# Down products of an FFN in plain fp32 instead of three split products, with the modulation rows of the next layer moved behind the sixth unit

## The edit

The down products become one fp32 matmul each, from the sparse rows and the gated down weights as they are; the copies to high and low halves of both go. The down products wait for each quarter of the sparse rows by itself. The multiply of unit u now waits for the down products of unit u - 2, as h is their operand. The four sums of comparisons become two wide ones, with the third test turned round. The down product of unit 5, then the mod rows and columns, stand behind the loop, ahead of the down products of units 6 and 7. The bounding of the gates moves to GpSimd's part of the attention of layer 1, ahead of the split of Wo. One chain semaphore now serves GpSimd through the whole kernel.

```diff
         wd_in = m.staging[:, 4096:6144]
-        wd = pair("wd", [P, I0 // P, DM])
+        wd = wd_in.rearrange("p (c d) -> p c d", d=DM)
         xn = buf("xn", [P, NT, DM])
         h32 = [buf(f"h32{n}", [P, KD, TOKENS]) for n in range(2)]
         sg, absh = buf("sg", [P, 4, TOKENS]), buf("absh", [P, 4, TOKENS])
         h = [buf(f"h{n}", [P, 4, TOKENS]) for n in range(2)]
-        cx, cy, cz, cs, ct = (buf(n, [P, 2, TOKENS], BF16) for n in ("cx", "cy", "cz", "cs", "ct"))
+        cx, cy, cz = (buf(n, [P, 2, TOKENS], BF16) for n in ("cx", "cy", "cz"))
+        sums = buf("sums", [P, 4, TOKENS], BF16)
         wins = buf("wins", [P, 4, TOKENS], BF16)
-        hs = [pair(f"hs{n}", [P, 4, TOKENS]) for n in range(2)]
-        wmod, cwide, sgn = buf("wmod", [P, KD, 6 * DM]), buf("cwide", [P, KD, P]), buf("sgn", [P, DM])
+        wmod, cwide = buf("wmod", [P, KD, 6 * DM]), buf("cwide", [P, KD, P])
         p_gate, p_up = (ctx.enter_context(nc.psum_tensor(f"ff0_{n}", [P, 4, TOKENS], F32)) for n in ("gate", "up"))
         p_x = [ctx.enter_context(nc.psum_tensor(f"ff0_x{n}", [P, KD, TOKENS], F32)) for n in range(2)]
         p_y = [ctx.enter_context(nc.psum_tensor(f"ff0_y{n}", [P, BANK], F32)) for n in range(2)]
-        wu_hi, wu_ready, wd_gated, wd_hi, wd_ready = (sem(n) for n in ("wu_hi", "wu_ready", "wd_gated", "wd_hi", "wd_ready"))
+        wu_hi, wu_ready, wd_ready = (sem(n) for n in ("wu_hi", "wu_ready", "wd_ready"))
...
                 def down(u):
                     c, half = divmod(u, 2)
                     if u == 0:
-                        pe.wait_ge(wd_ready, 1)
-                    pe.wait_ge(hs_ready, u + 1)
+                        pe.wait_ge(wd_ready, I0 // P)
                     if c and not half:
                         pe.wait_ge(added, 2 * c)
                     for e in range(4):
+                        pe.wait_ge(sparse, 4 * u + e + 1)
                         for n in range(2):
-                            mm = product(pe, p_y[n][:, 0:DM], hs[u % 2][:, e, n * P:(n + 1) * P], wd[:, 2 * e + half, :],
-                                         half == 0 and e == 0, half == 1 and e == 3)
+                            mm = pe.matmul(p_y[n][:, 0:DM], h[u % 2][:, e, n * P:(n + 1) * P], wd[:, 2 * e + half, :],
+                                           start=(half == 0 and e == 0), stop=(half == 1 and e == 3))
                     mm.then_inc(down_mm, 1)
 
...
                     if half and c + 2 < CHUNKS:
                         turn_x(c + 2)
-                    if u == UNITS - 3:
-                        mod_rows(0)
-                    elif u == UNITS - 2:
-                        mod_rows(1)
-                        mod_columns()
-                for u in range(UNITS - 3, UNITS):
+                down(UNITS - 3)
+                mod_rows(0)
+                mod_rows(1)
+                mod_columns()
+                for u in range(UNITS - 2, UNITS):
                     down(u)
...
-                def sparse_hi(u):
-                    act.wait_ge(sparse, 4 * u + 4)
-                    if u >= 2:
-                        act.wait_ge(down_mm, u - 1)
-                    act.activation(hs[u % 2].hi[:, :, :], h[u % 2][:, :, :], ACT.Copy).then_inc(hs_hi, 1)
 
...
                     silu(u)
                     if u in (2, 4):
                         scale_shift(u // 2 + 1)
-                    if u:
-                        sparse_hi(u - 1)
                     magnitude(u)
-                    if u == UNITS - 3:
-                        read_rows()
-                    elif u == UNITS - 2:
-                        read_gates()
-                sparse_hi(UNITS - 1)
+                read_rows()
+                read_gates()
...
                     dve.wait_ge(up_mm, u + 1)
                     if u >= 2:
-                        dve.wait_ge(hs_hi, u - 1)
+                        dve.wait_ge(down_mm, u - 1)
                     dve.tensor_tensor(h[u % 2][:, :, :], sg[:, :, :], p_up[:, :, :], ALU.mult).then_inc(mul_done, 1)
...
                     dve.wait_ge(compared, u * 3 + 3)
-                    dve.tensor_tensor(cs[:, :, :], cx[:, :, :], cy[:, :, :], ALU.add).then_inc(summed, 1)
-                    dve.tensor_tensor(ct[:, :, :], cx[:, :, :], cy[:, 1::-1, :], ALU.add).then_inc(summed, 1)
+                    dve.tensor_tensor(sums[:, 0:2, :], cx[:, :, :], cy[:, :, :], ALU.add).then_inc(summed, 1)
+                    dve.tensor_tensor(sums[:, 2:4, :], cx[:, :, :], cy[:, 1::-1, :], ALU.add).then_inc(summed, 1)
                     dve.wait_ge(summed, u * 2 + 2)
-                    dve.tensor_tensor(wins[:, 0, :], cs[:, 0, :], cz[:, 0, :], ALU.add).then_inc(won, 1)
-                    dve.tensor_tensor(wins[:, 1, :], cs[:, 1, :], cz[:, 0, :], ALU.subtract).then_inc(won, 1)
-                    dve.tensor_tensor(wins[:, 2, :], cz[:, 1, :], ct[:, 0, :], ALU.subtract).then_inc(won, 1)
-                    dve.tensor_tensor(wins[:, 3, :], ct[:, 1, :], cz[:, 1, :], ALU.add).then_inc(won, 1)
-                    dve.wait_ge(won, u * 4 + 4)
-                    for e, (test, bound) in enumerate(((ALU.is_ge, 2.0), (ALU.is_ge, 1.0), (ALU.is_ge, 0.0), (ALU.is_le, 1.0))):
+                    dve.tensor_tensor(wins[:, 0:4:3, :], sums[:, 0:4:3, :], cz[:, :, :], ALU.add).then_inc(won, 1)
+                    dve.tensor_tensor(wins[:, 1:3, :], sums[:, 1:3, :], cz[:, :, :], ALU.subtract).then_inc(won, 1)
+                    dve.wait_ge(won, u * 2 + 2)
+                    for e, (test, bound) in enumerate(((ALU.is_ge, 2.0), (ALU.is_ge, 1.0), (ALU.is_le, 0.0), (ALU.is_le, 1.0))):
                         kept = h[u % 2][:, e, :]
                         dve.scalar_tensor_tensor(out=kept, in0=wins[:, e, :], scalar=bound, in1=kept, op0=test, op1=ALU.mult).then_inc(sparse, 1)
-
-                def sparse_lo(u):
-                    out = hs[u % 2]
-                    dve.wait_ge(hs_hi, u + 1)
-                    dve.tensor_tensor(out.lo[:, :, :], h[u % 2][:, :, :], as_f32(out.hi[:, :, :]), ALU.subtract).then_inc(hs_ready, 1)
...
-                    if u:
-                        sparse_lo(u - 1)
                     if u == UNITS - 1:
                         add(CHUNKS - 2)
                     sparsify(u)
-                sparse_lo(UNITS - 1)
                 stats(CHUNKS - 2)
                 add(CHUNKS - 1)
                 stats(CHUNKS - 1)
 
             @block.gpsimd
             def _(pool):
+                chain = m.pool_chain.on(pool)
                 for k in range(KD):
                     pool.tensor_scalar(cwide[:, k, :], m.ones[:, :], m.csil[:, 1, k:k + 1], 1.0, ALU.mult, ALU.mult).then_inc(c_wide, 1)
                 pool.wait_ge(m.staged, 48)
                 pool.wait_ge(wu_ready, KD)
                 for c in range(I0 // P):
                     rows = wd_in[:, c * DM:(c + 1) * DM]
-                    pool.tensor_tensor(rows, rows, m.gate[:, 0, 1, :], ALU.mult).then_inc(wd_gated, 1)
-                pool.wait_ge(wd_gated, I0 // P)
-                flat = wd("p c d -> p (c d)")
-                pool.tensor_scalar(flat.hi, wd_in, 1.0, 1.0, ALU.mult, ALU.mult).then_inc(wd_hi, 1)
-                pool.wait_ge(wd_hi, 1)
-                pool.tensor_tensor(flat.lo, wd_in, as_f32(flat.hi), ALU.subtract).then_inc(wd_ready, 1)
+                    pool.tensor_tensor(rows, rows, m.gate[:, 0, 1, :], ALU.mult).then_inc(wd_ready, 1)
 
                 for c in (2, 3):
                     pool.wait_ge(hx_hi, c + 1)
                     pool.tensor_tensor(m.hT.lo[:, :, chunk_cols(c)], h32[c % 2][:, :, :], as_f32(m.hT.hi[:, :, chunk_cols(c)]), ALU.subtract)\
                         .then_inc(hx_ready, 1)
-
-                chain = Chain(pool, signed)
-                pool.wait_ge(mod_read, 3)
-                for n in range(2):
-                    out = m.gate[:, 1, n, :]
-                    chain.run(pool.tensor_scalar(sgn[:, :], out, 0.0, 2.0, ALU.is_ge, ALU.mult))
-                    chain.run(pool.tensor_scalar(sgn[:, :], sgn[:, :], -1.0, 1.0, ALU.add, ALU.mult))
-                    chain.run(pool.tensor_tensor(out, out, sgn[:, :], ALU.mult))
-                    chain.run(pool.tensor_scalar(out, out, 0.25, 1.0, ALU.max, ALU.mult))
-                    chain.run(pool.tensor_tensor(out, out, sgn[:, :], ALU.mult))
...
+        sgn = m.causal[:, 0:DM]
...
             @block.gpsimd
             def _(pool):
-                chain = Chain(pool, sem("wo_chain"))
+                chain = m.pool_chain.on(pool)
+                for n in range(2):
+                    out = m.gate[:, 1, n, :]
+                    chain.run(pool.tensor_scalar(sgn[:, :], out, 0.0, 2.0, ALU.is_ge, ALU.mult))
+                    chain.run(pool.tensor_scalar(sgn[:, :], sgn[:, :], -1.0, 1.0, ALU.add, ALU.mult))
+                    chain.run(pool.tensor_tensor(out, out, sgn[:, :], ALU.mult))
+                    chain.run(pool.tensor_scalar(out, out, 0.25, 1.0, ALU.max, ALU.mult))
```

(49 more changed lines are left out.)

## The program it belongs to

```python
h = _layernorm(x, axis=-1) * (1 + cb) + sb
x = x + gb * _L0_ffn_ref(h, L0_ffn_w_gate, L0_ffn_w_up, L0_ffn_w_down)
mod = (_silu(L1_c) @ L1_wmod).reshape(L1_c.shape[0], 6, 1, -1)
sa, ca, ga, sb, cb, gb = (mod[:, 0], mod[:, 1], mod[:, 2], mod[:, 3], mod[:, 4], mod[:, 5])
ga = (2 * (ga >= 0) - 1) * jnp.maximum(jnp.abs(ga), 0.25)
gb = (2 * (gb >= 0) - 1) * jnp.maximum(jnp.abs(gb), 0.25)
...
# _L0_ffn_ref: x 1024 x 256, w_gate and w_up 256 x 1024, w_down 1024 x 256
h = jax.nn.silu(jnp.einsum('bsh,hi->bsi', x, w_gate)) * jnp.einsum('bsh,hi->bsi', x, w_up)
h_sparse = _sparsify_2to4(h)          # of each 4 neighbours keep the 2 largest magnitudes
return jnp.einsum('bsi,ih->bsh', h_sparse, w_down)
```

## The kernel as it stood

| | before |
|---|---|
| time, median of 3 runs | 795.38 us (795.17 to 795.42) |
| the profiled execution | 796.95 us, span 795.1 us, granted clock 0.98 |
| PE busy | 724.7 us (91%) |
| PEld busy | 626.6 us (79%) |
| DVE busy | 569.1 us (72%) |
| ACT busy | 451.9 us (57%) |
| POOL busy | 387.0 us (49%) |

### Its profile

The page is one execution under the profiler, slowest core; times in us unless marked ns, Lnnn a source line. Parts: engine busy times, 40 slices in busy tenths (PEclk is TensorE's granted clock), DMA queues, the critical chain, the costliest instruction groups (busy, mean ns, idle before and its releaser), DMA issues. The chain is left out here.

```text
span 795.1 us, 12529 instructions
## 1 busy us (share of the span) xinstructions
PE 724.7 (91%) x4436; PEld 626.6 (79%) x4436; DVE 569.1 (72%) x1281; ACT 451.9 (57%) x923; POOL 387.0 (49%) x412
## 2 busy tenths in 40 slices
PE   5797999999999999999999778996989999889997
PEld 4576888888888888888888668996777778667787
DVE  4456767677776787667877798987578887666667
ACT  3355666666666676666665424431668876646432
POOL 5692685535855367553450260041525554304873
PEclk9988999999999999999999998998999999999999
DMA  6000000000000000004000220001300000000001
GB/s 244 1 14 8 14 9 20 14 8 14 21 15 7 7 14 14 14 10 165 7 14 1 84 49 1 2 1 35 125 1 0 2 0 1 1 4 0 2 2 54
DMA packets 19084, 19.87 MB, mean 25 GB/s; under 512 B 2126, under 2 KB 16974, under 8 KB 19022
## 3 DMA queue, kind: packets, MB, share of 16 engines
q1 hardware_dynamic: 18206, 18.41, 7.2%
q10 hardware_dynamic: 816, 0.66, 0.2%
HBM read 18.01 MB, written 1.05 MB: 24 GB/s over the span
## 5 line engine op out<-in xcount | busy, mean ns | idle before, releaser
L880 POOL TENSOR_TENSOR at_swapped<-at_swapped,at_sin 128x512 f32<-128x512 f32 x40 | 51.6, 1291 | 136.6 <-ACT at_swapped L603 136.6
L625 ACT ACTIVATE at_probs<-at_probs,at_negmax 128x128 f32<-128x128 f32 (+7 forms) x128 | 99.6, 778 | 28.6 <-DVE at_negmax L709 26.7
L709 DVE CUSTOM_DVE_ANT_0 at_probs<-at_scores,causal 128x128 f32<-128x128 f32 (+7 forms) x128 | 96.1, 751 | 16.8 <-PE at_scores L59 16.2
L518 PE MATMUL at_turn<-ident_sb,at_probs 128*128 128x128 f32 x576 | 85.8, 276 | 15.2 <-DVE at_full_T_lo L725 14.2
L518 PEld LDWEIGHTS at_turn<-ident_sb,at_probs 128*128 128x128 f32 x576 | 67.0, 141 | 24.1 <-issue 11.9
L618 ACT ACTIVATE at_edge_T_hi<-at_turn 128x128 fp32r<-128x128 f32 (+3 forms) x128 | 55.6, 434 | 35.4 <-PE at_turn L518 35.0
L57 PE MATMUL at_scores<-at_kT_hi,room 128*128 128x512 f32 (+1 forms) x192 | 66.8, 348 | 4.4 <-DVE at_v L691 3.5
L58 PE MATMUL at_scores<-at_kT_lo,room 128*128 128x512 f32 (+1 forms) x192 | 66.9, 348 | 0.0
L618 ACT ACTIVATE at_full_T_hi<-at_turn 128x512 fp32r<-128x512 f32 x64 | 38.2, 597 | 50.1 <-PE at_turn L518 48.1
L59 PE MATMUL at_scores<-at_kT_hi,room 128*128 128x512 f32 (+1 forms) x192 | 66.4, 346 | 0.0
L725 DVE TENSOR_TENSOR at_edge_T_lo<-at_turn,at_edge_T_hi 128x128 fp32r<-128x128 f32 (+3 forms) x128 | 61.4, 480 | 1.4 <-ACT at_edge_T_hi L618 1.0
(11 more groups left out here) (405 smaller groups left out, 2377.6 us busy)
## 6 DMA issues: line engine op xcount, KB each, us to landing
at_wq_in<-L_attn_Wqkv SPq DMA_DIRECT2D x16, 128.0 KB, 2.2
at_wo_in<-L_attn_Wo SPq DMA_DIRECT2D x16, 128.0 KB, 2.0
staging<-L_ffn_routed_w SPq DMA_DIRECT2D x7, 256.0 KB, 4.9
ff_wmod<-L_wmod SPq DMA_DIRECT2D x1, 1536.0 KB, 6.4
at_wmod<-L_wmod SPq DMA_DIRECT2D x1, 1024.0 KB, 7.7
staging<-L_ffn_w_gate SPq DMA_DIRECT2D x1, 1024.0 KB, 5.1
staging<-L_ffn_w_up SPq DMA_DIRECT2D x1, 1024.0 KB, 7.1
staging<-L_ffn_w_down SPq DMA_DIRECT2D x1, 1024.0 KB, 9.5
```

Of the source, the lines that this page charges most:

```text
L518: mm = pe.transpose(p_turn[t % 2][:, b - b0, :], probs[:, s % 4, b * P:(b + 1) * P], m.ident[:, :])
L625: act.activation(row, row, ACT.Exp, scale=-1.0, bias=negmax[:, unit % 4:unit % 4 + 1], accum_out=rowsum[:, unit // NT % 2, i:i + 1])\
L709: dve.tensor_tensor_reduce(out=probs[:, s % 4, 0:width], in0=p_scores[s % 2][:, 0:width], in1=m.causal[:, S - width:], scale=-1.0, scalar= ...
L880: pool.tensor_tensor(swapped[:, r % 2, :], swapped[:, r % 2, :], sin[:, cols], ALU.mult).then_inc(rope_turned, 1)
```

## Timing with the edit

The edit saved 1.4% of the run time.

The changed kernel took 784.2 us, median of four executions (783.09 to 785.98), beside 795.4 us for the kernel before; ratio 0.9861, 95% interval 0.9838 to 0.9884, so 11.2 us or 1.4% faster. A second set gave 785.86 us beside 795.25 us, ratio 0.9872 (0.9849 to 0.9894), 9.4 us less.

What follows compares the result with a forecast made beforehand. The prediction took TensorE's waits in layer 0's FFN, and the clock lost with them, as the main cost to remove: 795.4 - 10.3 (FFN, net) + 2.4 (sign operations) = 787.5 us, range 784.5 to 791.5.

Steps and rivals of the forecast that it cites:

- the net gain in the FFN: FFN of layer 0: waits, clock and tail gains less the dearer down products, -8.9 - 3.5 - 2.5 + 4.6 = -10.3 us.
- the charge for the sign operations: Attention 1: ten sign operations on GpSimd, 9.5 us, now ahead of the split of Wo, charged with 2.4 us.
- The price of plain fp32: FFN down products: 0.427 us each instead of 0.355 us, so 4.6 us more TensorE work over 64 products.
- The waits for low halves: FFN of layer 0: TensorE's 8.9 us of waiting for the low halves of the sparse rows goes.
- the clock lost behind the first: FFN, after the first wait for low halves: mean granted clock 0.86 over 25 us, some 3.5 us to gain.
- the tail: End of the FFN: 2.5 us more gained from the tail's lower clock and the last down product's earlier start.
- The mod rows in the tail: End of the FFN: mod rows and columns leave the loop for idle time ahead of the last down product.
- GpSimd's split of the down weights: Start of the FFN: the split, running beside VectorE, was named as going too, with no time of its own.
- The first scaling of probabilities: Attention 1: GpSimd's first scaling comes 3.1 us late behind the sign operations, after 6.37 us idle before.

## Review

### Why the time came out 0.3 us below the range

The forecast was 787.5 us, between 784.5 and 791.5, and the measurement 784.2 us (795.4 us before). The main cause of the gain is the FFN of layer 0, 87.87 us instead of 99.45 us: TensorE waits 2.7 us in it instead of 14.2 us, above all no longer for halves of its operands, at the first down products and at the end of the stage, and it no longer loses its clock behind those waits. Direction and cause were forecast; two terms of the sum were mis-sized, and both made the forecast too slow: the net gain in the FFN, by 1.3 us, and the charge for the sign operations, by 2.1 us. That the result lay outside the range and not inside is within the spread of the runs: in a second set the changed kernel took 785.86 us beside 795.25 us, 9.4 us less.

**The price of plain fp32 was right.** It was put at 0.427 us for a down product instead of 0.355 us, 4.6 us in all. Between two points of the loop with one unit's eight down products between them and no wait of TensorE, the distance is 8.51 us before and 9.10 us after: 0.074 us each, or 4.7 us for 64. (The prediction read four mod products as 1.54 to 1.71 us; its row shows a distance of 1.54 us and a duration of 1.89 us, and only the 1.71 us gives 0.427.) The Trainium skill, "FP8 and Floating Point Precision", section TensorE Precision Notes, says that true fp32 goes through the array in four passes. The trace agrees: by estimate, four times 256 columns, if a column takes one cycle at 2.4 GHz, the upper of the two clock levels, are 0.427 us, and a product is two records in the profile (16 for eight products).

**The waits for low halves, 8.9 us, were right, and the clock lost behind the first was put too high.** After the change no down product waits for the sparse rows, and the granted clock is 1.00 from the first down product on. The prediction took the clock of 0.86 over 25 us (475 to 500 us) as 3.5 us lost behind the first wait, but 4.2 of these 25 us were the wait itself. Behind it 24 matmuls took 4.93 us, and 2.80 us is what 24 take at a clock of 1.00 there: 2.1 us. For the tail 2.5 us was put: the wait for an addition to x, 0.9 us, and the last 24 matmuls at a clock of 0.64 over 4.7 us, 1.7 us, make 2.6 us. With the halves and GpSimd's split of the weights put back into the changed kernel the FFN of layer 0 took 92.60 us instead of 87.87 us.

**The mod rows in the tail did what was said.** They were to fill idle time of TensorE at the end of the stage. Put back into the loop they cost 4.0 us of FFN, and the kernel took 789.3 us: TensorE waited 2.1 us ahead of unit 6's down products, and the last 16 products took 8.86 us instead of 7.15 us, at a granted clock of 0.84 instead of 1.00. The two parts overlap, as either alone mends part of the tail: undoing this order costs 4.0 us and undoing the halves with the split 4.7 us, but the change as a whole made the FFN 11.6 us shorter (99.45 to 87.87 us).

**The first mis-sized term: the gain in the FFN, put at 10.3 us net, was 11.6 us.** The step that failed was to name GpSimd's split of the down weights as going and to put it at nothing. TensorE waited 3.0 us for the first multiply before and 1.3 us after, 1.7 us that the sum lacks, and the 1.4 us too much for the clock hid most of it. The terms as measured, 8.9 + 2.1 + 2.6 + 1.7 - 4.7 us, make 10.6 us; the remaining 1.0 us is not assigned. With the split alone put back, its results unread, the FFN was 3.2 us longer and the kernel took 787.7 us, so the split is 3.2 of the 4.7 us that it costs together with the halves. Four normalisations of VectorE took 4.26 us beside it instead of 2.61 us and a comparison 2.86 us instead of 0.69 us. TensorE's wait for the first multiply was 3.0 us again, and the 24 matmuls behind it took 4.32 us instead of 2.94 us, at a clock of 0.64. In the kernel before those matmuls did not slow down, as the clock behind the same wait was 1.00; so only the wait's 1.7 us of the 3.2 us are surely a part of the 11.6 us. The row that told of the split stood in the trace before: four normalisations of the same size took 1.38 us at the start of the stage, with GpSimd idle, and 4.28 us beside its work. Timelines of DVE and POOL, kernel before:

```profile
452.49 1.38 DVE L1151 TENSOR_SCALAR ff_xn<-x,meanvar,rstd 128x256 f32<-128x256 f32 x4
...
462.92 4.28 DVE L1151 TENSOR_SCALAR ff_xn<-x,meanvar,rstd 128x256 f32<-128x256 f32 x4
...
469.45 2.87 DVE L1170 TENSOR_TENSOR ff_cx<-ff_absh 128x512 bf16<-128x512 f32 x1 [1.13 <-ACT ff_absh L1111]
...
467.13 4.64 POOL L1244 TENSOR_TENSOR ff_wd_lo<-staging,ff_wd_hi 128x2048 fp32r<-128x2048 f32 x1
```

The comparison began at 469.45 us and ended at 472.32 us, half a microsecond behind the split's end at 471.77 us, as if it had been held until GpSimd was through. The Trainium skill, "SBUF — State Buffer", section Who interferes with whom, says that a VectorE instruction with two inputs in SBUF contends with a GpSimd instruction that reads SBUF. The trace agrees, 2.87 us against 0.69 us; the multiply just ahead of it, with one input in PSUM, took 1.20 us beside the split and 1.21 us without it. The same section says that `tensor_scalar`, which the normalisations are, can contend as well, in a mode that takes both ports; 4.26 us against 2.61 us agrees, though no run shows the mode.

**The second mis-sized term: the sign operations in attention 1, charged with 2.4 us, cost 0.3 us by the profiles.** That is by how much the stretch behind the FFN grew (244.35 to 244.68 us). The first scaling of probabilities did come 2.5 us late (3.1 us were forecast), and TensorE's first transposition of them 1.2 us late. But by the third transposition nothing was left of it: TensorE had waited 1.9 us there for VectorE before, and now 1.6 us. With and without the operations it began 43.07 and 43.05 us behind the FFN. The kernel took 785.69 us without them and 785.86 us with them, which is too uncertain to exclude 2.4 us by itself. The step that failed was to carry a delay at one start through to the end without asking for the next wait on the same path.

With both terms as measured in the profiles: 795.4 - 11.6 + 0.3 = 784.1 us.

What the first pair of profiles suggested, a gain of 2.5 us in attention 0, is not shown to be one: the FFN began at 448.75 us in the first profile of the changed kernel and at 451.48 us in its second, at 451.30 us in the kernel before, and at 451.63 us in the kernel before with only the chain semaphore of the change.

### What to carry to other kernels

Price every operation that a change deletes by what runs beside it, too: compare one operation's rows with and without the neighbour. Take the loss to a low clock from the matmuls that ran slow, not from a window with a wait in it. Follow a delay to the next place where the consumer waits anyhow before it is charged to the end. Work of TensorE that nobody needs soon belongs ahead of the last product that must wait for its operand; here that also held the clock (1.00 instead of 0.84 over the last 16 products).

### What the runs showed that was not expected

The same wait can cost the clock or not. In the kernel before, TensorE waited 2.20 us in attention 0 and its matmuls then ran slow; in the changed kernel it waited 2.26 us at the same product and did not slow down. PE timeline before, then after:

```profile
23.25 0.80 PE L57 MATMUL at_proj<-hT_hi,at_wk_hi 128*128 128x512 f32 x1 [2.20 <-DVE hT_lo L800]
23.84 0.63 PE L58 MATMUL at_proj<-hT_lo,at_wk_hi 128*128 128x512 f32 x1
```

```profile
23.25 0.50 PE L57 MATMUL at_proj<-hT_hi,at_wk_hi 128*128 128x512 f32 x1 [2.26 <-DVE hT_lo L800]
23.58 0.39 PE L58 MATMUL at_proj<-hT_lo,at_wk_hi 128*128 128x512 f32 x1
```

A matmul of 512 columns takes 0.63 us in the one and 0.39 us in the other, and the granted clock from 20 to 30 us is 0.83 against 1.00. In the changed kernel profiled again it was 0.83 too, with the same instructions; in the changed kernel with the mod rows back in the loop, where attention 0 is the same, it was 1.00, and the FFN began at 448.72 us. Over the eight profiles of this case its start lay between 448.72 and 451.85 us. The first matmul behind those projections and the mod columns started at 28.54 us before and at 27.14 us after: 1.4 of the 2.5 us by which the start of the FFN moved. One pair of profiles doesn't tell this from a gain.
